# A decoder layer with scores in 32-row tiles, k spread by GpSimd alone, and 32 keys for early queries

**Trace summary.** One profiled execution on the slowest core, in us unless ns is written; L12 is line 12 of the kernel. 1 busy time (PEld: TensorE's weight loads), 2 busy tenths in 40 slices (PEclk: granted clock), 3 DMA queues, 4 the chain that ended last, 5 costly groups with the idle time before them and its releaser, 6 DMA issues.

```text
span 601.2 us, 22996 instructions
## 1 busy us (share of the span) xinstructions
PE 527.9 (88%) x9312; PEld 370.4 (62%) x9312; DVE 416.3 (69%) x1453; ACT 369.0 (61%) x643; POOL 330.8 (55%) x603
## 2 busy tenths in 40 slices
PE   2699998989999999988999999998989989999741
PEld 1467776656677767755666666666646656666530
DVE  2567777766767765375587778777867787779743
ACT  2356566557777777766766666666656666666520
POOL 6766667745755556341337554655465447554563
PEclk9899999999999999999999999999999999999876
DMA  5610000000000001001112111111111011111001
GB/s 160 188 38 3 3 1 2 3 3 1 1 2 1 2 5 26 1 11 28 27 32 49 29 40 33 49 30 43 29 48 28 27 48 50 28 34 22 20 19 35
DMA packets 24986, 17.97 MB, mean 30 GB/s; under 512 B 3120, under 2 KB 21424, under 8 KB 24880
## 3 DMA queue, kind: packets, MB, share of 16 engines
q1 hardware_dynamic: 24448, 16.43, 10.4%
q10 hardware_dynamic: 432, 0.07, 0.1%
HBM read 9.67 MB, written 4.19 MB: 23 GB/s over the span
## 4 chain that ended last, share of the span: by engine, by line
PE 58%; SPq 9%; ACT 8%; DVE 7%; issue 7%; POOL 6%; DMA 4%; POOLq 0%; DVEq 0%; ACTq 0%
SPq L394 8%; PE pair L1145 7%; PE pair L1179 7%; PE pair L1194 6%; PE pair L1213 6%; PE pair L1258 5%; PE pair L1114 5%; PE pair L1223 4%; PE pair L1036 4%; DMA k_exp<-k_sb 3%; ACT gel L718 3%; PE pair L1107 3%; PE pair L1232 2%; PE pair L1201 2%; PE pair L1049 2%
## 5 line engine op out<-in xcount | busy, mean ns | idle before, releaser
L718 ACT ACTIVATE gel<-pair 128x1024 f32<-128x1024 f32 x64 | 65.5, 1024 | 75.4 <-PE pair L1213 75.4
L926 DVE TENSOR_REDUCE neg_max<-pair 128x16 f32<-128x1024 f32 x64 | 60.9, 951 | 20.3 <-PE pair L1201 20.2
L1194 PE MATMUL pair<-k_exp,qT 64*32 64x256 f32 (+1 forms) x1024 | 57.5, 501 | 8.5 <-DMA k_exp<-k_sb 7.7
L1179 PEld LDWEIGHTS pair<-w,gel 128*128 128x128 f32 x512 | 60.3, 192 | 7.4 <-issue 5.5
L1223 PEld LDWEIGHTS pair<-v,gel 128*32 128x32 f32 x4096 | 41.7, 110 | 37.1 <-ACT gel L718 31.2
L1179 PE MATMUL pair<-w,gel 128*128 128x128 f32 x512 | 62.2, 276 | 1.0 <-ACT gel L643 1.0
L1223 PE MATMUL pair<-v,gel 128*32 128x18 f32 x4096 | 48.2, 187 | 15.5 <-ACT gel L718 12.8
L1145 PE MATMUL pair<-hT,w 128*128 128x512 f32 x128 | 58.5, 597 | 1.9 <-ACT lev L638 1.3
L712 ACT ACTIVATE gel<-gel,row_scale 128x512 f32<-128x512 f32 x80 | 54.4, 719 | 4.8 <-DVE gel L939 4.8
L303 POOL TENSOR_SCALAR veps_c<-mv_c 128x4 f32<-128x4 f32 x16 | 3.7, 229 | 96.0 <-issue 89.8
L303 POOL TENSOR_SCALAR veps_b<-mv_b 128x4 f32<-128x4 f32 x32 | 7.8, 245 | 81.6 <-DVE mv_b L295 45.8
(11 more groups left out here) (127 smaller groups left out, 1228.5 us busy)
## 6 DMA issues: line engine op xcount, KB each, us to landing
X<-in_x SPq DMA_DIRECT2D x16, 256.0 KB, 3.0
cT<-in_ctx SPq DMA_DIRECT2D x16, 256.0 KB, 2.9
out_rows<-X SPq DMA_DIRECT2D x16, 256.0 KB, 2.5
k_exp<-k_sb SPq DMA_DIRECT2D x160, 16.0 KB
w<-in_L_attn_w SPq DMA_DIRECT2D x2, 256.0 KB, 3.3
w_kv<-in_L_attn_wk SPq DMA_DIRECT2D x1, 64.0 KB, 3.2
w_q<-in_L_attn_wq ACTq DMA_DIRECT2D x1, 64.0 KB, 3.0
w_kv<-in_L_attn_wv SPq DMA_DIRECT2D x1, 64.0 KB, 3.1
```

Of the source, the lines that this page charges most:

```text
L718: nc.scalar.activation(pT[par], pair[par][:, :, :].rearrange("p a c -> p (a c)"), ACT.Copy).then_inc(pT_ready, 1)
L926: nc.vector.tensor_reduce(neg_max[par][:, :].rearrange("p (a h) -> p a h", a=2), scores, AX.X, ALU.max, negate=True).then_inc(max_ready, 1)
L1179: last = nc.tensor.matmul(bank(6 + q)[:, P * t:P * (t + 1)], gel[:, q, f, P * t:P * (t + 1)], w_2[:, f, :], start=(f == 0), stop=(f == NF ...
L1194: nc.tensor.matmul(pair[t % 2][b * QW:(b + 1) * QW, half, 0:HH * width], qT[p][rows, batch + first:batch + first + QW], keys, start=True, ...
```

**Timings so far.**

- median of 3 runs: 599.19 us (598.56 to 599.45)
- profiled execution, its own time: 602.87 us
- its span: 601.2 us
- busy share: TensorE, VectorE, ScalarE, GpSimd: 88%, 69%, 61%, 55%
- chain that ended last: PE 58%, DMA queue of SyncE 9%, ScalarE 8%, VectorE 7%, issue 7%, GpSimd 6%, DMA 4%
- mean granted TensorE clock: 0.972 of full speed

**Task.**

```python
# linear attention, 16 heads of 8 features
phi_q, phi_k = elu(q) + 1, elu(k) + 1
kv  = einsum('bshd,bshe->bhde', phi_k, v);  z = sum(phi_k, axis=1)
out = einsum('bshd,bhde->bshe', phi_q, kv) / (einsum('bshd,bhd->bsh', phi_q, z) + 1e-6)
x = x + out @ wo
x = x + lookup_gelu(layernorm(x) @ w1) @ w2

# cross attention, 16 heads of 8 features, 64 queries and 64 keys
scores = einsum('bhqd,bhkd->bhqk', q, k) / sqrt(8)
m = mask[:, None, :, None] + triu(ones, 1)        # mask is by query row
scores = where(m != 0, -1e9, scores)
ctx = einsum('bhqk,bhkd->bqhd', softmax(scores), v) @ WO
```

**Change tried.** Six things change together.

- Scores use 32 feature rows ("quads"): k is spread into 4 head slots, all by GpSimd; the ten DMAs, the zeroing of the k buffers and the 64-row mask go. A tile's scores are issued in two parts: the causal terms and quads 0 and 2 (`scores_open`, ahead of weighing the values two tiles earlier), then quads 1 and 3 (`scores_close`, at the start of the slot).
- Odd tiles keep 32 keys per head to the end: 4 transposes in place of 8, a copy of 512 columns in place of 1024, and values weighed by v in a second layout, v4, that GpSimd copies from v2. What a masked row takes from the late keys is one more matmul per sequence with `future`, which VectorE makes from a mask loaded per group.
- GpSimd no longer writes ones and zeros into the odd tiles' rows.
- In phase 1 VectorE divides (`attend`) ahead of phi_q and takes the statistics one group earlier and last; TensorE transposes the next rows ahead of the k and v product, and ScalarE copies them ahead of exp(k).
- The constants that only phase 3 needs are made by GpSimd in seven parts in phase 2, not at the start.
- Around the first tile of phase 3 ScalarE's work is in another order.

```diff
-        k_exp = [sb(f"k_exp{i}", [P, HH, GW]) for i in range(2)]
+        k_exp = [sb(f"k_exp{i}", [P, HQ, GW]) for i in range(2)]      # HQ = 4
...
-                for b in range(2):
-                    for h in range(HDMA):
-                        rows = slice(b * S + h * DH, b * S + (h + 1) * DH)
-                        sp.dma_start(k_exp[q][rows, h, :], k_sb[rows, :])\
-                            .then_inc(kexp_loaded[q], 16)
...
             # GpSimd, spread_k
-                for h in range(HDMA, HH):
+                for h in range(HQ):
                     last = nc.gpsimd.tensor_scalar(k_exp[q][:, h, :], k_sb[:, :],
-                                                   half_mask[:, h:h + 1], 0.0, ALU.mult, ALU.add)
+                                                   quad_mask[:, h:h + 1], 0.0, ALU.mult, ALU.add)
...
+            def spread_v(g, q):
+                pool.wait_ge(v2_ready, g + 1)
...
+                        nc.gpsimd.tensor_copy(
+                            v4[q][slot * QW:(slot + 1) * QW, :, :, slot, 0:DH],
+                            heads[h * S:h * S + QW, :, :, j, h, 0:DH]).then_inc(v4_ready, 1)
...
-            for s in range(2):
-                zero(k_exp[s])
-            pipeline(pool, phase2, first=2, last=NG - 4)
+            for s in range(2, NG - 3):
+                phase2(s, s % 2)
+                if 3 <= s <= 9:
+                    pool.wait_ge(ln_a.offs, 2 * s)
+                    late_constants(s - 3)
...
             # ScalarE, copy_pT
-                nc.scalar.activation(pT[par], pair[par][:, :, :].rearrange("p a c -> p (a c)"),
-                                     ACT.Copy).then_inc(pT_ready, 1)
+                nc.scalar.activation(pT[par], flat[:, 0:GW] if n % 2 else flat, ACT.Copy)\
+                    .then_inc(pT_ready, 1)
...
             # VectorE, phase1
-                if exists(s + 3):
-                    statistics1(s + 3, 1 - p)
-                if second_norm(s + 3):
-                    statistics2(s + 3 - NG, 1 - p)
+                if s < 0:
+                    statistics1(2, 0)
+                if exists(s):
+                    attend(s, p)
                 ... phi_q, phi_k ...
+                if exists(s + 4):
+                    statistics1(s + 4, p)
+                if second_norm(s + 4):
+                    statistics2(s + 4 - NG, p)
...
+            def future_keys(g, q):     # VectorE, once a group
+                nc.vector.tensor_scalar(future[q][:, :, :], mask_rows[q][:, :, :], 0.0,
+                                        late_key[:, 0:1], ALU.not_equal, ALU.mult)
...
             # TensorE
+            def quad_scores(n, quads):
+                for quad in quads:
+                    rows = slice(quad * QW, (quad + 1) * QW)
+                    heads = slice(quad % 2 * HQ * width, (quad % 2 + 1) * HQ * width)
                     for b in range(QB):
                         batch = (t // 2 * QB + b) * S
+                        last = nc.tensor.matmul(
+                            pair[t % 2][b * QW:(b + 1) * QW, quad // 2, heads],
+                            qT[p][rows, batch + first:batch + first + QW],
+                            k_exp[p][rows, :, batch:batch + width],
+                            start=False, stop=quad % 2 == 1)
...
+            def scores_open(n):        # causal terms, then
+                quad_scores(n, (0, 2)).then_inc(s_opened, 1)
+            def scores_close(n):
+                pe.wait_ge(s_opened, n + 1)
+                quad_scores(n, (1, 3)).then_inc(s_done, 1)
...
             # turn_probabilities
-                for i in range(HH):
+                for i in range(HH // 2 if n % 2 else HH):
...
             # weigh_values, odd tiles
+                    for b in range(QB):
+                        nc.tensor.matmul(bank(7)[b * QW:(b + 1) * QW, 0:H * HV],
+                            future[p][:, t // 2, b * QW:(b + 1) * QW], v2[p][...],
+                            start=True, stop=False)
+                    for i in range(QB):
+                        for b in range(QB):
+                            last = nc.tensor.matmul(
+                                bank(7)[b * QW:(b + 1) * QW, QB * HV * i:QB * HV * (i + 1)],
+                                pT[1][:, P * i + b * QW:P * i + (b + 1) * QW],
+                                v4[p][...], start=False, stop=i == QB - 1)
...
             # phase3
-                    if t < TG - 1 and exists(s):
-                        scores(s * TG + t + 1, t + 1, p)
+                    elif exists(s) and s * TG + t + 1 < NT:
+                        scores_close(s * TG + t + 1)
...
+                        if s * TG + t + 2 < NT:
+                            scores_open(s * TG + t + 2)
                         weigh_values(s * TG + t, t, p)
```

More of the change, by code:

```diff
@@ L89, in decoder_layer @@
         row_scale = sb("row_scale", [P, NT])
-        row_masked = sb("row_masked", [P, NT])
+        late_key = sb("late_key", [P, 1])
+        mask_rows = [sb(f"mask_rows{i}", [P, 2, P], I32) for i in range(2)]
+        future = [sb(f"future{i}", [P, 2, P]) for i in range(2)]
         ident = sb("ident", [P, P])
@@ L130, in decoder_layer @@
         s_late = big[:, 0:1024]
-        s_early = [big[:, 1024:2048], sb("s_early1", [P, H * S])[:, :]]
-        pT = [big[:, 2048 + 1024 * i:2048 + 1024 * (i + 1)] for i in range(2)]
+        s_early = [big[:, 1024 + 512 * i:1024 + 512 * (i + 1)] for i in range(2)]
+        pT = [big[:, 2048:3072], big[:, 3072:3584]]
         cT = [sb(f"cT{i}", [P, GW]) for i in range(2)]
@@ L138, in decoder_layer @@
         v2 = [sb(f"v2{i}", [P, 2 * TG, HH, 2, HV]) for i in range(2)]
+        v4 = [sb(f"v4{i}", [P, 2 * TG, QB, QB, HV]) for i in range(2)]
         neg_max = [sb(f"neg_max{i}", [P, H]) for i in range(2)]
-        y2 = sb("y2", [P, TG, D])
+        y2 = xn[0]
         y2T = sb("y2T", [P, GW])
+        causal = y2T[:, :].rearrange("p (h k) -> p h k", k=S)
         moe_out = [sb(f"moe_out{i}", [P, TG, 2 * D + TOPW]) for i in range(2)]
@@ L217, in decoder_layer @@
             ("xq_done", "xk_done", "q_ready", "k_ready"))
-        zeroed = sem("zeroed")
         kexp_ready = sem("kexp_ready")
-        kexp_loaded = [sem(f"kexp_loaded{i}") for i in range(2)]
-        xv_done, v2_ready = sem("xv_done"), sem("v2_ready")
+        xv_done, v2_ready, v4_ready = sem("xv_done"), sem("v2_ready"), sem("v4_ready")
+        mask_loaded = [sem(f"mask_loaded{i}") for i in range(2)]
         s_done, max_ready, sub_ready, exp_ready = (sem(n) for n in
             ("s_done", "max_ready", "sub_ready", "exp_ready"))
+        s_opened = sem("s_opened")
         p_xposed, pT_ready, pv_done = sem("p_xposed"), sem("pT_ready"), sem("pv_done")
@@ L381, in _ @@
             load_ctx(0, 0)
[L383 to L390, removed]
-                for b in range(2):
-                    for h in range(HDMA):
-                        rows = slice(b * S + h * DH, b * S + (h + 1) * DH)
-                        sp.dma_start(k_exp[q][rows, h, :], k_sb[rows, :])\
-                            .then_inc(kexp_loaded[q], 16)
+            load_mask(0, 0)
+            load_mask(1, 1)
             def phase3(s, p):
-                if exists(s + 1):
-                    spread_k(s + 1, 1 - p)
                 if exists(s + 2):
+                    if s >= 0:
+                        sp.wait_ge(future_ready, s + 1)
+                        load_mask(s + 2, p)
                     after(sp, xv_done, s + 1)
@@ L434, in rows2, with late_constants @@
                              lambda t: xn[p][:, t, :], mv[p], negm, rstd[p])
+            def late_constants(part):
+                if part == 0:
+                    const(nc.gpsimd.memset(quad_mask[:, :], 1.0))
+                    for b in range(4):
+                        m = quad_mask[b * QW:(b + 1) * QW, :]
+                        const(select(out=m, in_=m, compare_op=ALU.is_ge, fill=0.0, base=0,
+                                     pattern=[[-DH, HQ]], channel_multiplier=1))
+                        const(select(out=m, in_=m, compare_op=ALU.is_ge, fill=0.0, base=DH - 1,
+                                     pattern=[[DH, HQ]], channel_multiplier=-1))
+                if part == 1:
+                    const(nc.gpsimd.memset(causal, 0.0))
+                if part in (1, 2):
+                    b = part - 1
+                    c = causal[b * S:(b + 1) * S, :, :]
+                    const(select(out=c, in_=c, compare_op=ALU.is_ge, fill=NEG, base=S - QW,
+                                 pattern=[[0, HH], [-1, S]], channel_multiplier=1))
+                if part in (3, 4):
+                    i = part - 3
+                    const(nc.gpsimd.memset(v2[i][:, :, :, :, :], 0.0))
+                    for h in range(2):
+                        const(nc.gpsimd.memset(v2[i][h * S:(h + 1) * S, :, :, h, DH:HV], 1.0))
+                    const(nc.gpsimd.memset(moe_out[i][:, :, 2 * D + NE:], LOWEST))
+                if part == 2:
```

(143 more changed lines are left out.)

46 lines of the change are left out of this document (14 added, 32 removed).

**Outcome.** Run time went down by 1.7%.

| | before | after |
|---|---|---|
| median | 598.88 us (4 runs) | 587.63 us (3 runs: 586.08, 587.63, 589.93) |
| ratio to before | 1 | 0.9834, 95% interval 0.9805 to 0.9863 |
| profiled execution, its span | 602.87, 601.2 us | 587.63, 585.9 us |
| busy, in us: TensorE, VectorE, ScalarE, GpSimd | 527.9, 416.3, 369.0, 330.8 | 515.8, 417.7, 358.2, 346.4 |

One further execution of the changed kernel, 664.97 us at a mean granted clock of 0.745, is left out. The change gains 1.7% by the ratio, about 10 us (11.3 between the two medians), and not the 27 us that were forecast. The trace before is of the execution of 602.87 us, 4 us above that kernel's median.

The account below looks back on a forecast made before the run. TensorE was taken to bound phase 3. From 599 us, 27 (phase 3, 1.7 a group), 3 (start) and 1 (phase 2) came off, about 568; with 4 us held back for new waits, 572 us, range 559 to 588.

Parts of the forecast that it names:

- TensorE bounds phase 3, four transposes fewer save 1.1 us a group: Phase 3: TensorE, busy 289 of 314 us, sets the pace; two odd tiles a group with four transposes each save 1.1 us.
- that 0.4 us: Phase 3: ScalarE's copy for odd tiles shrinks by about 0.4 us of 1.02; mentioned beside waits that come back.
- the k wait of 0.97 us goes: Phase 3: the 0.97 us wait for k DMAs ahead of a group's first scores goes; part returns as other waits.
- VectorE gets another instruction, hold back 4 us: Phase 3: VectorE, busy three quarters of it, gets one more instruction a group; 4 us held back for new waits.
- the scores cost the same in two parts: Phase 3: half the columns per matmul but two parts that do not overlap, so 1.09 us stays about 1.09.
- weighing the odd tiles' values is even: Phase 3: weighing the odd tiles' values should cost about the same as before.
- phase 1: nothing: Phase 1: the wait for hT goes, but the k and v product comes later on a nearly as long loop; nothing counted.
- start, 3 us; phase 2, 1 us: Start: moving GpSimd's constants gives back about 3 us; phase 2: without the zeroing it may gain 1 us.
- The feared way to a slower kernel: Phase 3: GpSimd's in-order program delays layer norm rows and first scores some 2.5 us a group; about 610 us; slower 0.05.

**Why the forecast size was wrong.**

The forecast was 27 us, nearly all of it from phase 3: 1.7 us a group there. Measured are about 10 us, and in phase 3 0.8 us a group by the middle period and 0.9 by the mean.

**The main cause of the gain** is that the loop through the k DMAs is gone. It ran over the copy of k, a store that waited for GpSimd's rows, ten DMA issues of 0.62 to 0.65 us one behind the other and a landing of 1.96 us to the first scores. It held phase 3 at about 19.5 us a group and made it irregular: in its slowest group, 22.96 us, the landing took 3.57 us. With four of the ten DMAs taken out of the old kernel and two more slots filled by GpSimd instead, phase 3 lost 9.2 us of the 13.0 us that the whole change takes off it in the traces, and the whole kernel took 589.6 us where the old one took 597.6 beside it. The second part is ScalarE's narrower copy of the odd tiles: with that copy and their transposes at full width again the changed kernel took 595.2 us. What the narrow copy would bring in the old kernel was not tried. The Trainium skill ("DMA: Bandwidth & Descriptors", "Issuing engines are not separate DMA queues") calls the time that a sequencer takes to start a DMA usually small relative to the DMA. Here one issue of a 16 KB copy took a third of the 1.96 us to its landing, and ten of them together three times as long as that; the measurement decides.

**Step "TensorE bounds phase 3, four transposes fewer save 1.1 us a group": failed.** With the eight transposes of the odd tiles back in the changed kernel the period stayed at 18.68 us, though TensorE had 0.66 us more to do. The step was a sum of work on the busiest engine, in a pipeline whose period is a loop over several engines: 7.8 us of TensorE, 8.2 of VectorE and 2.5 of ScalarE, and the odd tiles' transposes lie beside it. What the shorter odd tiles gained was ScalarE's: with the wide copy back as well (1.02 us for 0.60) the period rose by 0.43 us to 19.11. The prediction named that 0.4 us and gave it no term of its own.

**Step "the k wait of 0.97 us goes": right that it goes, wrong in size.** The 0.97 us was one group's; TensorE waited for these DMAs in eleven groups, 0.7 us on average. Ten DMAs down to six took 0.32 us off the middle period and 0.65 us off the mean, and no wait for them was left. The direct wait is not the worth of a loop: what counts is the distance to the next one. In the old kernel the next was TensorE's own order plus one copy of ScalarE, 19.17 us; in the changed kernel it is the one over VectorE, ScalarE and TensorE, 18.68 us. From there, less work for TensorE beside that loop gains nothing.

**Step "VectorE gets another instruction, hold back 4 us": the right engine, far too little.** VectorE's run is 8 us of the loop of 18.68 us, and its 0.34 us instruction for the masked rows alone costs 0.27 us a group; without it from the third group on the kernel took 581.6 us. With ScalarE's copy of v moved ahead of the fourth tile's exponents the loop did not get shorter (588.5 us, 18.65 to 18.67 us a group): the chain then stays on VectorE for 12 us. The share of busy time hid this: 15.6 of 18.7 us looks like slack, but 1.5 of the remaining 3.1 us are short gaps between dependent instructions, and only one wait of 1.6 us a group is real. The Trainium skill ("Perfetto Trace Analysis", "Identifying the Most-Contended Engine") names occupancy as the way to find the engine to optimise, but for TensorE the share of its weight loads and not of its matmuls. The trace bears that out: by matmuls TensorE leads with 17.7 of 18.7 us, and that is what the prediction went by; by weight loads it has 12.3, and VectorE leads with 15.6.

**Step "the scores cost the same in two parts": mis-sized.** Their time on TensorE rose from 57.5 to 68.5 us, 0.7 us a group: an instruction of 256 columns took 0.38 us where one of 512 had taken 0.61. The Trainium skill ("TensorEngine Tiling (Array Packing)", "Restrictions and Gotchas") says that different row tiles cannot use one PSUM bank at the same time; two quads of a half share one here, and the code's wait between the parts fits that, but no run tried it without. The step "weighing the odd tiles' values is even" was mis-sized as well: all weighing together rose from 48.2 to 55.4 us. What the two cost in the end was not tried; parts of both lie on the loop.

**Step "phase 1: nothing": failed.** The prediction saw that the k and v product comes later on a loop nearly as long, and called it even. A group is 0.20 us slower, 3.2 us over the phase. In the chain of waits the new loop goes through the layer norm's statistics, which now stand ahead of the masking of the head sums. With the old order of phase 1 back the changed kernel took 582.5 us; what each of its moves costs by itself stays open.

**Step "start, 3 us; phase 2, 1 us".** Phase 2 gained 1.06 us around the zeroing, as said. At the start TensorE reached its fourth q product 4.1 us earlier in the two traces, but the size of the gain cannot be told from them: with the same code at the start the changed kernel reached it at 33.15 us in one run, with a granted clock of 1.00 from 22 to 34 us, and at 35.50 in another, with 0.92. The old start took 37.21 us at a granted clock of 0.72 in that window, and 34.48 us at 0.99, and in that second run TensorE did not wait for the third group's rows at all. With the nearest clocks on record the gain is 1.3 us (34.48 to 33.15), or 2.0 with the old order of phase 1 on both sides (34.48 to 32.49), and even there the old code's run had 0.93 in the first 22 us against 1.00.

The feared way to a slower kernel, GpSimd holding up each group, did not happen: it is busy 11.9 of 18.67 us, and in phase 3 TensorE waits for it only once, at 567 us in the last groups, for 6.4 us as it did before.

**What to carry to other kernels.**

In a steady pipeline first measure the period, then find the loop that makes it in the chain of waits, and then the length of the next loop: a change gains at most about the difference between the two, however much work it takes off the busiest engine. To size an engine's room, add its gaps between dependent small instructions to its busy time and count only its real waits. When an instruction that nobody waits for is moved to the end of a step, check what opens the next step on that engine.

**What the chip showed that was not expected.**

- The scores of a late tile with 32 rows and half the columns took 0.61 to 0.82 us for the first part and 0.66 us for the second, 16 instructions each, against 1.09 us for 16 instructions of the 64-row form in one piece.
- The steady periods repeat to 0.03 us between runs and between kernels that share a loop (18.67 to 18.70 us in nearly every group, with four transposes or with eight). A period in one trace resolves 0.2%, where single runs of the kernel before spread from 595.5 to 602.9 us.
- TensorE's granted clock in the first 34 us differs from run to run of the same code (1.00 or 0.92 from 22 to 34 us), and the start of the run with 0.92 is 2.4 us longer: its first k and v product took 3.43 us and not 2.32.
